# Key projection of all heads by seven block products (Strassen) in a stage of its own, scores ahead of attention in a step

**Profile.** How to read it: one execution, slowest core, us unless ns; L and a number is a source line. 1 busy time by engine, 2 the same in 40 slices (tenths; PEclk the granted TensorE clock), 3 DMA queues, 4 the chain that set the end, 5 groups by cost and what they waited for, 6 DMA issues and landing times.

```text
span 1071.4 us, 16826 instructions
## 1 busy us (share of the span) xinstructions
PE 1037.1 (97%) x5946; PEld 903.5 (84%) x5946; DVE 659.0 (62%) x1189; ACT 458.9 (43%) x1090; POOL 313.4 (29%) x236
## 2 busy tenths in 40 slices
PE   8989999999999999999999999999999999799995
PEld 7778888888888888888888888888888888578784
DVE  5766666666666666666666666666666666853615
ACT  6866343434343434343434343434343434254251
POOL 1645040404040404040404040404040402343204
PEclk9999999999999999999999999999999999899998
DMA  9402020202020202020202020202020300300011
GB/s 299 134 1 84 2 84 1 83 0 83 0 83 0 83 0 83 0 83 0 83 0 83 0 83 0 83 0 83 0 83 0 122 1 20 109 21 1 1 40 40
DMA packets 20698, 52.39 MB, mean 49 GB/s; under 512 B 3136, under 2 KB 7232, under 8 KB 20672
## 3 DMA queue, kind: packets, MB, share of 16 engines
q1 hardware_dynamic: 20672, 52.06, 14.6%
HBM read 49.95 MB, written 2.10 MB: 49 GB/s over the span
## 4 chain that ended last, share of the span: by engine, by line
PE 88%; DVE 5%; POOL 2%; ACT 2%; issue 1%; DMA 1%; DVEq 0%; SPq 0%; POOLq 0%; ACTq 0%
PE psum L1330 25%; PE psum L1332 25%; PE psum L1331 25%; PE psum L1336 8%; PE psum L1337 3%; PE psum L1463 3%; DMA raw<-in_dft 1%; POOL rows L511 1%; DVE st L1045 0%; PE psum L1568 0%; DVE wts L1012 0%; POOL stat L581 0%; DVE rsum L1240 0%; ACT xn_hi L647 0%; POOL stat L583 0%
## 5 line engine op out<-in xcount | busy, mean ns | idle before, releaser
L539 POOL TENSOR_TENSOR smx<-far,bias 128x512 f32<-128x512 f32 x64 | 82.7, 1292 | 423.2 <-DVE smx L1068 421.5
L735 ACT ACTIVATE smx<-smx,nmax 128x128 f32<-128x128 f32 x256 | 99.8, 391 | 231.8 <-DVE nmax L1074 231.8
L976 DVE TENSOR_TENSOR qk<-psum,qk 128x512 fp32r<-128x512 f32 x136 | 93.2, 687 | 105.1 <-ACT qk L647 105.1
L1330 PE MATMUL psum<-wv_lo,cx_hi 128*128 128x256 f32 x512 | 149.7, 292 | 0.3 <-DVE xn_lo L976 0.3
L1332 PE MATMUL psum<-wv_hi,cx_hi 128*128 128x256 f32 x512 | 144.5, 282 | 0.0
L1331 PE MATMUL psum<-wv_hi,cx_lo 128*128 128x256 f32 x512 | 144.5, 282 | 0.0
L647 ACT ACTIVATE qk<-psum 128x512 fp32r<-128x512 f32 x136 | 80.8, 596 | 140.7 <-PE psum L1332 140.6
L976 DVE TENSOR_TENSOR vv_lo<-psum,vv_hi 128x512 fp32r<-128x512 f32 x64 | 44.2, 691 | 124.9 <-ACT vv_hi L647 124.9
L489 POOL TENSOR_TENSOR wqk_lo<-raw,wqk_hi 128x1024 fp32r<-128x1024 f32 x31 | 74.3, 2396 | 127.8 <-ACT wqk_hi L647 127.8
L1330 PE MATMUL psum<-wo_lo,at_hi 128*128 128x512 f32 x256 | 105.9, 414 | 1.1 <-issue 1.1
L1330 PE MATMUL psum<-cx_lo,wqk_hi 128*128 128x512 f32 x256 | 100.3, 392 | 1.8 <-DVE wqk_lo L976 1.8
(11 more groups left out here) (184 smaller groups left out, 2351.7 us busy)
## 6 DMA issues: line engine op xcount, KB each, us to landing
raw<-in_wqk SPq DMA_DIRECT2D x32, 512.0 KB, 3.4
raw<-in_wv SPq DMA_DIRECT2D x16, 512.0 KB, 4.3
raw<-in_wo SPq DMA_DIRECT2D x16, 512.0 KB, 3.3
raw<-in_ffn SPq DMA_DIRECT2D x10, 512.0 KB, 3.3
raw<-in_dft SPq DMA_DIRECT2D x7, 512.0 KB, 4.6
acc<-in_x SPq DMA_DIRECT2D x2, 1024.0 KB, 9.1
raw<-in_ctxT SPq DMA_DIRECT2D x4, 512.0 KB, 10.2
bias<-in_bias SPq DMA_DIRECT2D x32, 64.0 KB, 1.8
```

Source lines behind the costliest of these rows:

```text
L539: nc.gpsimd.tensor_tensor(bm, far[:, HB * hf:HB * hf + HB, :], g_, ALU.add).then_inc(s_bm_ready, 1)
L735: a.activation(exps[:, b, :], scores_sb[:, b, :], ACT.Exp, bias=nmax[:, 1, b:b + 1], accum_out=esum[:, 0, b:b + 1]).then_inc(s_exp_done, 1)
L976: return v.tensor_tensor(dst, src, hi, ALU.subtract)
L1330: mm(out, lhs(0), rhs(1), start=first, stop=False)
```

**Starting point.**

- time, median of 3 runs (lowest to highest): 1074.19 us (1074.11 to 1076.26)
- span of the profiled execution: 1071.4 us
- TensorE (PE) busy: 1037.1 us, 97%, 5946 matmuls
- VectorE (DVE) busy: 659.0 us, 62%
- ScalarE (ACT) busy: 458.9 us, 43%
- GpSimd (POOL) busy: 313.4 us, 29%
- moved by DMA: 52.39 MB, mean 49 GB/s
- chain that ended last: PE 88%, DVE 5%, POOL 2%, ACT 2%

**Computes.**

```python
x = _layernorm(x + _L0_attn_ref(x), axis=-1)          # first stage
...
x = _rmsnorm(hidden_states, ln_weight)
h_q = (x @ w_q.T).reshape(b, lq, H, DH)               # H, DH = 32, 128
h_k = (key_value_states @ w_k.T).reshape(b, lk, H, DH)
h_v = (key_value_states @ w_v.T).reshape(b, lk, H, DH)
score = jnp.einsum('bqhd,bkhd->bhqk', h_q, h_k) + position_bias[None]
score = jnp.where(m, score, -jnp.inf)
score = softmax(score)
attn = jnp.einsum('bhqk,bkhd->bqhd', score, h_v).reshape(b, lq, H * DH)
out = attn @ w_out.T
```

**Change tried.** The keys of all heads are computed ahead of the loop. For a pair of heads the weights (256 x 512) and the context (512 x 1024) are each cut into 2 x 2 blocks; seven products of blocks replace eight, in the Winograd form of Strassen's scheme. The sums of context blocks are formed once, those of weight blocks for each pair on GpSimd (four of 128 x 256), and seven sums of products on VectorE. The four blocks of keys of a pair go to DRAM (256 KB each) and come back one for each step; there ScalarE and GpSimd split them. The first stage's second half, the layer norm and its transposes are laid between the pairs of the new stage. In a step the scores of the next step now come before the attention of this one, and values are cut in two around the transposes. One buffer instead of four serves the gather that is behind the condition.

```diff
+            def k_product(p, block):
...
+                for c in range(2):
+                    last = mm3(product_bank(p, block)[:, :], lambda i: k_weights(i, block)[:, c * P:(c + 1) * P],
+                               lambda i: rows_of(i, c), c == 0, c == 1)
+                last.then_inc(s_kp_mm, 1)
...
+            def k_pair_dve(p):
...
+                v.tensor_tensor(u2, product_bank(p, S2), xcopy, ALU.add).then_inc(s_tu2, 1)
...
+                v.tensor_tensor(u3, product_bank(p, S3), u2, ALU.add).then_inc(s_tu3, 1)
...
+                if due(p):
+                    dve.wait_ge(s_kst[C22], 16 * p)
+                v.tensor_tensor(staged[C22], product_bank(p, S1), u3, ALU.add).then_inc(s_c[C22], 1)
...
+                v.tensor_tensor(staged[C12], product_bank(p, S1), u2, ALU.add).then_inc(s_tu4, 1)
...
+                v.tensor_tensor(staged[C11], product_bank(p, A12), xcopy, ALU.add).then_inc(s_c[C11], 1)
...
+                v.tensor_tensor(staged[C21], product_bank(p, A22), u3, ALU.add).then_inc(s_c[C21], 1)
...
+                v.tensor_tensor(staged[C12], product_bank(p, S4), staged[C12], ALU.add).then_inc(s_c[C12], 1)
...
+            t_sums(0)
+            t_low(0)
+            t_sums(1)
+            t_low(1)
+            for block in (S2, S3, S1, S4):
+                k_weights_lo(0, block)
             top(0)
             top(1)
...
+            for j in range(4):
+                square_lo(1, j)
+            for p in range(PAIRS):
+                k_pair_dve(p)
...
+            ctx_hi(0)
+            ctx_hi(1)
+            t_hi(0)
             ctx_hi(2)
+            ctx_hi(3)
+            t_hi(1)
+            for block in range(BLOCKS):
+                k_weights_hi(0, block)
+            for tile in range(HB):
+                lag0(tile)
+                mirror(tile)
             for j in range(4):
                 square(1, j)
...
             dft(1)
-            project(1, 0, 0, 0)
-            values(0, 0, 0)
-            for tile in range(HB - 1):
-                corr(HB + tile)
-                transposes(tile)
-            transposes(HB - 1)
-            corr(B - 1)
-            values(1, 0, 2)
-            project(0, 0, 0, 0)
-            count_general(1)
-            values(2, 0, 4)
+            for p in range(PAIRS):
+                k_pair_pe(p)
+                if p == 0:
+                    count_general(0)
+                if p == 1:
+                    for tile in range(HB, B):
+                        corr(tile)
+                if p == 3:
+                    count_general(1)
+                if p in (5, 7, 9, 11):
+                    transposes(p - 5)
+                    transposes(p - 4)
+            project(0, 0, 0)
+            values(0, 0, 0, 0)
+            values(0, 0, 0, 1)
+            values(1, 0, 2, 0)
+            values(1, 0, 2, 1)
             scores(0)
+            values(2, 0, 4, 0)
+            values(2, 0, 4, 1)
...
                     if front:
-
-                        for which in ((1, 0) if is_first(g) and j == 1 else (0, 1)):
-                            project(which, n + 1, *nxt(g, j))
+                        project(n + 1, *nxt(g, j))
                     if last and j == 3:
                         outputs(n - 2, g, 2)
+                    if more:
+                        values(n + 2, g + (j >= 2), (2 * j + 4) % B, 0)
                     turn_probs(n)
-                    if not (last and j >= 2 or is_first(g) and j == 0):
-                        values(n + 2, g + (j >= 2), (2 * j + 4) % B)
-                    attend(n, g, j)
...
+                    if more:
+                        values(n + 2, g + (j >= 2), (2 * j + 4) % B, 1)
                     if front:
                         scores(n + 1)
...
+                    attend(n, g, j)
                     if not (isinstance(g, int) and (g == 0 and j < 2 or last and j == 3)):
                         outputs(n - 2, g - (j < 2), (2 * j + 4) % B)
```

More of the change, by code:

```diff
@@ L1 @@
+import itertools
 from contextlib import ExitStack
@@ L128, in build @@
         s_dft_lo = sem("dft_lo")
-        s_w_hi = sem("w_hi")
-        s_w_lo = sem("w_lo")
-        s_qk00_lo = sem("qk00_lo")
+        s_cx_hi = sem("cx_hi")
+        s_cx_lo = sem("cx_lo")
+        s_t_sum = sem("t_sum")
+        s_tt_hi = sem("tt_hi")
+        s_tt_lo = sem("tt_lo")
+        s_s_sum = sem("s_sum")
+        s_ks_hi = sem("ks_hi")
+        s_ks_plo = sem("ks_plo")
+        s_ks_vlo = sem("ks_vlo")
+        s_kp_mm = sem("kp_mm")
+        s_xc = sem("xc")
+        s_tu2 = sem("tu2")
+        s_tu3 = sem("tu3")
+        s_tu4 = sem("tu4")
+        s_c = [sem(f"c{i}") for i in range(4)]
+        s_kst = [sem(f"kst{i}") for i in range(4)]
+        s_kf = [sem(f"kf{i}") for i in range(4)]
+        s_wv_landed = sem("wv_landed")
+        s_wq_landed = sem("wq_landed")
+        s_wo_landed = sem("wo_landed")
+        s_wv_hi = sem("wv_hi")
+        s_wv_lo = sem("wv_lo")
+        s_wq_hi = sem("wq_hi")
+        s_wq_lo = sem("wq_lo")
+        s_wo_hi = sem("wo_hi")
+        s_wo_lo = sem("wo_lo")
+        s_f_hi = sem("f_hi")
+        s_fp_lo = sem("fp_lo")
         s_consts = sem("consts")
@@ L275, in shifted @@
         def shifted(hf, n):
[L278 to L285, removed]
+            return rows[:, 1]
         def raw2(slot):
@@ L290, in turned, with k_piece, whole, k_half @@
         def turned(tile):
[L292 to L322, removed]
+            return banks[6 + tile % 2].rearrange("p (c n) -> p c n", c=DC)
+        WV_SLOT, WQ_SLOT, WO_SLOT = 3, 0, 1
+        def k_piece(p):
+            return K0_PIECE + p
+        def whole(slot):
+            return raw[:, slot]
+        def k_half(p, block):
+            n = {A11: 0, A12: 1, S1: 2, A22: 3, S4: 1}.get(block)
+            if n is not None:
+                return raw[:, k_piece(p) % SLOTS, 2 * P * n:2 * P * (n + 1)]
+            return ssum[:, 0 if block == S3 else 1]
+        A21_PLACE = S1
+        def k_weights(i, block):
+            return mix[:, 2 * PIECE * i + 2 * P * block:2 * PIECE * i + 2 * P * (block + 1)]
+        def t_rows(i, n, c):
+            return av[i][:, (2 * n + c) * HALF:(2 * n + c + 1) * HALF]
+        T1, T2, T3, T4 = range(4)
+        T_OF_BLOCK = {S1: T1, S2: T2, S3: T3, A22: T4}
+        def t_sum(n):
+            return flat(smx[:, n])
+        xcopy, u2, u3 = (flat(smx[:, i]) for i in range(3))
+        kf32 = kf.bitcast(F32)
+        staged = {C22: flat(smx[:, 3]), C21: flat(far[:, 0:HB]), C12: flat(far[:, HB:B]),
+                  C11: flat(rest)}
+        def kf_row(j):
+            return kf32[:, j * HALF:(j + 1) * HALF]
         def nxt(g, j):
@@ L439, in row @@
                 return x[i] if isinstance(i, int) else x[bass.ds(i, 1)].rearrange("o p n -> (o p) n")
[L441 to L445, removed]
-            def pair_loads(g):
[L448 to L457, removed]
+            for p in range(DFT_PIECES):
+                load(p, t["dft"][p])
@@ new lines, in _ @@
+            for n in range(CTX_PIECES):
+                load(DFT_PIECES + n, t["ctxT"][CTX_ORDER[n]])
+            load_rows(0)
+            load(k_piece(0), t["wk"][0])
+            sp.dma_start(lnw[:, :], t["ln_w"].partition_broadcast(P)).then_inc(s_lnw_landed, 16)
+            load(k_piece(1), t["wk"][1])
+            load_rows(1)
+            sp.dma_start(m8[:, :, :], t["mask"].rearrange("b q k -> q b k")).then_inc(s_mask_landed, 16)
+            load(k_piece(2), t["wk"][2])
+            load(k_piece(3), t["wk"][3])
@@ new lines, in load_wv, with load_wq, load_wo @@
+            def load_wv(g):
+                sp.dma_start(whole(WV_SLOT), row(t["wv"], g)).then_inc(s_wv_landed, 16)
+            def load_wq(g):
+                sp.dma_start(whole(WQ_SLOT), row(t["wq"], g)).then_inc(s_wq_landed, 16)
+            def load_wo(g):
+                if is_first(g):
+                    sp.wait_ge(s_ks_plo, 3 * 14 + 3)
+                    sp.wait_ge(s_ks_vlo, 4 * 14 + 4)
+                else:
+                    sp.wait_ge(s_wo_lo, g)
+                sp.dma_start(whole(WO_SLOT), row(t["wo"], g)).then_inc(s_wo_landed, 16)
@@ new lines, in _ @@
+            for p in range(PAIRS - 1):
+                for i in (C22, C11, C21, C12):
+                    store_block(p, i)
+                if p + SLOTS < PAIRS:
+                    load(k_piece(p + SLOTS), t["wk"][p + SLOTS])
+                elif p == 12:
+                    sp.wait_ge(s_ks_plo, 3 * 12 + 3)
+                    sp.wait_ge(s_ks_vlo, 4 * 12 + 4)
+                    load_wv(0)
+                elif p == 13:
+                    sp.wait_ge(s_ks_plo, 3 * 13 + 3)
+                    sp.wait_ge(s_ks_vlo, 4 * 13 + 4)
+                    load_wq(0)
@@ new lines, in _ @@
+            for j in range(4):
+                load_block(0, j)
+            for i in (C22, C11, C21, C12):
+                store_block(PAIRS - 1, i)
+            def pair_loads(g):
+                last = is_last(g)
+                if not last:
```

(134 more changed lines are left out.)

683 lines of the change are left out of this document (370 added, 313 removed).

**Outcome.** The kernel now needs 1.5% less time.

| | before | after |
|---|---|---|
| time, median (lowest to highest) | 1075.13 us (1074.11 to 1076.26) | 1058.62 us (1058.16 to 1058.91) |
| span of the profiled execution | 1071.4 us | 1056.8 us |
| TensorE busy | 1037.1 us, 5946 matmuls | 1014.0 us, 5850 matmuls |
| VectorE busy | 659.0 us | 730.2 us |
| GpSimd busy | 313.4 us | 481.7 us |

The ratio is 0.9852, with a 95% interval of 0.9835 to 0.9869: faster by 16.5 us. Four runs were made of each; the median of before moved by 0.9 us with the fourth, and its four times lie 2.1 us apart. The two profiled spans differ by 14.6 us, a little less than the medians.

A forecast was written before the change was run, and what follows sets the result against it. The prediction took TensorE to bound the loop and the new stage: 1074.2 us, less 21.8 us for 96 matmuls, plus a net 8 us of idle time, gives 1060 us, range 1050 to 1072.

The forecast's parts named there:

- Matmuls that go are time that goes: Loop, TensorE busy throughout: 96 fewer key matmuls at 0.227 us save 21.8 us, unless another bound comes to the front.
- should just be hidden: Loop step of 10.7 us: softmax with split and adds, about 6.6 us, against 7.9 us of TensorE work.
- the strongest way to a slower kernel: Loop: slack absent, transposes wait 0.5 us in 64 steps, 32 us come back, about 1092 us; slower given 0.09.
- The slack of 1.3 us: Shortened loop step: room left between the softmax chain of about 6.6 us and the 7.9 us of TensorE work covering it.
- The price at the start: New key stage and loop start: idle time that comes back, net of idle time that goes, about +8 us.
- 8 us ahead of the first product: After the second transform: TensorE idle 8 us while ScalarE and VectorE do sums, splits, weight blocks and lag tiles before squares.
- 5 us of uneven pairs: Key stage: some 5 us come back from uneven pairs while top and stats share VectorE.
- 2 to 3 us where the loop begins: Start of the loop after the key stage: 2 to 3 us of time come back.
- idle time that goes: Before the loop: the new stage covers x's layer norm, where TensorE stood idle 3.4 us in 60 to 80 us.
- +8: Whole kernel: net of the time that comes back against the idle time that goes, about 8 us added.
- VectorE has room in the new stage: Key stage: VectorE's sums and subtractions take some 5.6 of 9.5 us a pair, so TensorE should stay the bound.

The follow-up runs named there:

- the fastest version: Changed kernel with the context's low parts on VectorE instead of GpSimd and second-half squares ahead of lag tiles and top searches: 1049.6 us, ratio 0.9776 to the kernel before.

**Why the prediction was right.**

The main cause: the kernel is bound by TensorE, and seven block products for eight take 96 matmuls of 0.227 us from it, 21.8 us, while its idle time rises by 8.5 us, because of a wait of 12.9 us ahead of the new stage's first product. The change brought 16.5 us (1075.1 to 1058.6 us, ratio 0.9852), of which 14.6 us stand between the two profiled spans; 1060 us had been forecast. With an eighth product put back into each pair, the new stage and the new order alone took 1077.5 us, 0.4% more than the kernel before: the gain is the block products'.

- **Matmuls that go are time that goes.** A step fell from 13.38 to 10.66 us, which is twelve matmuls of 0.227 us, and in the new stage matmuls stand 0.227 us apart. The eighth product cost 19 to 20 us, against 21.8.
- **But only because the order of a step was changed with it.** The forecast said that the softmax "should just be hidden" in the shorter step, and gave as the strongest way to a slower kernel that the transposes wait 0.5 us in each step, at 1092 us. With attention put back ahead of the scores and nothing else changed, that is what happened: steps of 11.1 to 11.3 us and 1099.6 us in all, 41 us more than the changed kernel and slower than the one before. The kernel before with 96 key matmuls left out (half of the sum of one key block in four) took 1059.3 us, 14.6 us less, and 1054.1 us with the scores first. What the forecast did not see is that the old order had too little room: its probabilities ended 1.3 to 1.8 us ahead of the transposes, and a step of the changed kernel is 2.7 us shorter.
- **The slack of 1.3 us** was measured as 1.5 us (1.0 in one step of four) between VectorE's last add and the transposes. As a length it is real, as a reserve it is not: one reduction of 0.7 us put into that chain made the kernel 78 us slower, and two did no worse. Shifted by 0.7 us, VectorE's small operations met the split of the keys on GpSimd and waited for its end (a clamp of 128x4 values took 1.06 us instead of 0.16), which used up the slack; in one step of four the probabilities met the split of the output weights (2.60 us instead of 0.69), TensorE waited 2.4 us, and behind most of these waits the granted clock was 0.5 for 3.4 us. With the low part of the keys on VectorE, a move that itself cost 10 us, the same reduction cost 11 us. The forecast missed this coupling; it did no harm, since the changed kernel's VectorE passes just ahead of the split.
- **The price at the start: 8 us forecast, 5 to 7 us measured, from other parts.** The forecast put 8 us ahead of the first product, 5 us of uneven pairs and 2 to 3 us where the loop begins, 15 to 16 us, against idle time that goes, of which it named only 3.4 us; so its +8 was in part a guess. Measured were 12.9 us ahead of the first product, 1.7 us of waits between pairs and 4 us where the loop begins, 18.6 us. Against that went 7 to 8 us of idle time that the kernel before had between 40 and 101 us, and some 2 us in smaller places. With the busy time beyond the 21.8 us that went as well, 7.2 us of these came back between the two traces and 5.3 us between the medians. The 12.9 us have two causes that the forecast did not price: sums of context blocks took 2.7 to 2.9 us each on VectorE beside GpSimd's split of the context, not 0.69, and the squares stood behind four lag tiles and four searches. That the errors in the parts cancelled is luck, and the total within 2 us of the forecast owes much to it.
- **VectorE has room in the new stage**: right for pairs with nothing else to do. With 2.9 us more for VectorE in every pair the kernel took 1081.7 us, 23 us more; in the trace 14 of 18.8 us lie in the first five pairs, where searches, weights and statistics share VectorE.

What stays open: of the 14.6 us between the two traces some 0.9 us are not assigned to a place. That values are cut in two around the transposes was not tried apart from the rest. The two causes of the long start add up: low parts of the context on VectorE gave 1054.6 us, squares ahead of the lag tiles and the searches 1053.7 us, both together 1049.6 us, a ratio of 0.9776 to the kernel before.

**What to carry to other kernels.**

When work is taken from the bounding engine, each step gets shorter and the chain beside it does not: work out from the trace how far ahead of its use the last link ends, and if that is less than what a step loses, change the order within the step in the same edit. Look in the code for what the engine really waits for: in the kernel before it was the probabilities, in the changed one also the add behind them. Slack read from such gaps holds only as long as nothing meets anything new; an operation that another engine can lock out should be moved, or its partner should be, before the slack is spent. When a new stage is put ahead of a loop, go through the engines' queues at its head and put first what the first product waits for: here that was worth 8 to 9 us, half of what the whole change had brought.

**What the runs showed of the hardware.**

In these traces an operation of VectorE that met one of GpSimd could be held until that one ended, even a tiny one. A sum of 128x512 with both inputs in SBUF took 2.77 to 2.89 us beside GpSimd splits of 2.7 us and 0.69 us without them; a 128x4 clamp took 1.06 us instead of 0.16. The Trainium skill, page "SBUF — State Buffer", section "SBUF: two separate sides", states that the two engines share a pair of ports as an exclusive lock, taken by a VectorE operation with two SBUF inputs or in a mode that uses both ports, and that whoever starts first holds it to the end. By that rule the trace agrees in each of these rows; that the clamp, which has one SBUF input, ran in such a mode is not shown. In one row with an input in PSUM nothing was held: in the changed kernel's loop the second sum of scores, out of PSUM, starts at 523.00 us and takes 0.69 us, beside GpSimd's sum of bias and mask from 523.04 us on, which takes 1.30 us.

After the wait of 12.9 us TensorE's next matmuls stood 0.43 us apart up to 55.3 us, then 0.23; the granted clock was 0.5 up to there, the lower of its two levels of 1.2 and 2.4 GHz, and 1.00 behind it. Eleven matmuls at 0.2 us more make some 2.2 us of slow restart on top of the wait. It comes after shorter waits too: in the fastest version, behind 4.0 us, thirteen matmuls stood some 0.43 us apart, and in the loop with one reduction more the clock fell behind 11 of 14 waits of 2.4 us.

34 MB more of traffic, the round trip of the keys through DRAM, cost no time that the traces show: DMA share in the loop rose from 0.13 to 0.20, a block of 256 KB lands 2.6 us after its issue, and no wait of TensorE ends on one.
